# Load order of the first transfers, and a new order of the prologue, in an attention and feed-forward layer on 8 cores

## What was changed

1. SyncE issues the two loads of the other rows ahead of the first head's weights (`raw[0]`).
2. `scale` of own tile 1 goes from ScalarE to VectorE, so that ScalarE scales no own tile; of the other rows' tiles 4 to 7, ScalarE scales 4 and 5 (before: 5 and 6).
3. The rest of the expert weights (`split 4`) is taken by VectorE instead of GpSimd, behind the four scales.
4. `split 0` (rounding of the first head's weights on ScalarE, their rest on GpSimd) stands behind the turnings of the own tiles.
5. The second inverse root (`norm 1`) is started by Ln and Exp on ScalarE, as the first was, in place of a chain on VectorE alone.
6. The rest of the prologue's list is reordered: copies of own columns (`own`), splits of the up-projection, warm turnings and PSUM banks. A new kind of step, `exhigh`, is written, but no list has one, so it emits nothing.

```diff
 PROLOGUE = [
-    ("norm", 0, 0, None), ("split", 4, 0, "pool"), ("scale", 0, 0, "dve"), ("split", 0, 0, "pool"), ("scale", 0, 1, "act"),
-    ("scale", 0, 2, "dve"), ("scale", 0, 3, "dve"), ("xturn", 0, 0, 3), ("xturn", 0, 1, 5), ("xturn", 0, 2, 1), ("xturn", 0, 3, 4),
-    ("own", 0, 3, "pool"), ("warm", 0, 0, 0), ("warm", 0, 1, 2), ("norm", 0, 1, None), ("warm", 0, 2, 0), ("expert", 0, 0, 3),
-    ("own", 0, 0, "pool"), ("scale", 0, 4, "dve"), ("split", 5, 0, "pool"), ("warm", 0, 3, 0), ("scale", 0, 5, "act"), ("expert", 0, 1, 4),
-    ("expert", 0, 2, 1), ("scale", 0, 7, "dve"), ("scale", 0, 6, "act"), ("own", 0, 1, "pool"), ("split", 5, 1, "pool"),
-    ("expert", 0, 3, 7), ("qk", 0, 2, 6), ("qk", 0, 0, 5), ("xturn", 0, 4, 4), ("xturn", 0, 5, 1), ("split", 5, 2, "pool"),
-    ("own", 0, 2, "act"), ("split", 2, 0, "dve"), ("split", 5, 3, "dve"), ("up", 0, 0, 3), ("up", 0, 1, 7), ("qk", 0, 1, 1),
...
+    ("norm", 0, 0, None), ("scale", 0, 0, "dve"), ("scale", 0, 1, "dve"), ("scale", 0, 2, "dve"), ("scale", 0, 3, "dve"),
+    ("split", 4, 0, "dve"), ("warm", 0, 0, 1), ("warm", 0, 1, 0), ("xturn", 0, 0, 3), ("xturn", 0, 1, 6), ("xturn", 0, 2, 1),
+    ("xturn", 0, 3, 4), ("warm", 0, 2, 0), ("warm", 0, 3, 5), ("expert", 0, 0, 3), ("split", 0, 0, "pool"), ("own", 0, 2, "pool"),
+    ("own", 0, 0, "act"), ("split", 5, 0, "pool"), ("norm", 0, 1, None), ("expert", 0, 1, 4), ("expert", 0, 2, 3), ("scale", 0, 7, "dve"),
+    ("scale", 0, 6, "dve"), ("split", 5, 1, "dve"), ("expert", 0, 3, 7), ("scale", 0, 4, "act"), ("scale", 0, 5, "act"),
+    ("split", 2, 0, "pool"), ("qk", 0, 2, 6), ("qk", 0, 0, 5), ("own", 0, 3, "pool"), ("xturn", 0, 4, 4), ("xturn", 0, 5, 1),
+    ("split", 5, 2, "dve"), ("split", 5, 3, "pool"), ("up", 0, 0, 3), ("up", 0, 1, 7), ("own", 0, 1, "pool"), ("hid", 0, 0, None),
...
 ]
...
             sp.dma_start(eg_raw, eg_w).then_inc(s_eg, 16)
-            sp.dma_start(raw[0], w[0, 0]).then_inc(s_first[0], 16)
             for a in range(2):
                 rest = x[BLOCK:P].rearrange("p (t a) d -> p a t d", a=2)[:, a]
                 sp.dma_start(others[a * BLOCK:(a + 1) * BLOCK], rest).then_inc(s_others, 16)
+            sp.dma_start(raw[0], w[0, 0]).then_inc(s_first[0], 16)
             sp.dma_start(up_half(prob[:, 0:KT * INTER], 0), up_half(up_w, 0)).then_inc(s_upraw[0], 16)
...
-                elif (kind, i) == ("norm", 0):
-                    log, root = own_log()
+                elif kind == "norm":
+                    ts = slice(i * QT, i * QT + QT)
                     act.wait_ge(s_bias, 2)
-                    act.wait_ge(s_moments, 1)
-                    act.activation(log, moments[:, 0:QT, 1], ACT.Ln, bias=root_bias[:, 0:1], scale=LN_SCALE).then_inc(s_root, 1)
-                    act.wait_ge(s_root, 1)
-                    act.activation(root, log, ACT.Exp, bias=root_bias[:, 1:2], scale=-0.5).then_inc(s_root, 1)
+                    act.wait_ge(s_moments, i + 1)
+                    act.activation(tmp[:, ts], moments[:, ts, 1], ACT.Ln, bias=root_bias[:, 0:1], scale=LN_SCALE).then_inc(s_root, 1)
+                    act.wait_ge(s_root, 2 * i + 1)
+                    act.activation(guess[:, ts], tmp[:, ts], ACT.Exp, bias=root_bias[:, 1:2], scale=-0.5).then_inc(s_root, 1)
...
-                    if i == 0:
-                        own_deviations(dve, link)
-                    else:
-                        deviations_by_dve(dve, link, i)
+                    deviations_with_act(dve, link, i)
```

More of the change, by code:

```diff
@@ L72 @@
-    ("expert", 0, 2, 1), ("scale", 0, 7, "dve"), ("scale", 0, 6, "act"), ("own", 0, 1, "pool"), ("split", 5, 1, "pool"),
-    ("expert", 0, 3, 7), ("qk", 0, 2, 6), ("qk", 0, 0, 5), ("xturn", 0, 4, 4), ("xturn", 0, 5, 1), ("split", 5, 2, "pool"),
-    ("own", 0, 2, "act"), ("split", 2, 0, "dve"), ("split", 5, 3, "dve"), ("up", 0, 0, 3), ("up", 0, 1, 7), ("qk", 0, 1, 1),
-    ("hid", 0, 0, None), ("hid", 0, 1, None), ("up", 0, 2, 5), ("up", 0, 3, 7), ("hid", 0, 2, None), ("hid", 0, 3, None), ("up", 1, 0, 6),
@@ L76 @@
[L76 to L87, removed]
@@ L88 @@
-    ("flip", 2, 1, None), ("flip", 2, 2, None), ("exp", 2, 2, None), ("pv", 0, 3, None), ("exp", 2, 3, None), ("flip", 2, 3, None),
+    ("norm", 0, 0, None), ("scale", 0, 0, "dve"), ("scale", 0, 1, "dve"), ("scale", 0, 2, "dve"), ("scale", 0, 3, "dve"),
+    ("split", 4, 0, "dve"), ("warm", 0, 0, 1), ("warm", 0, 1, 0), ("xturn", 0, 0, 3), ("xturn", 0, 1, 6), ("xturn", 0, 2, 1),
+    ("xturn", 0, 3, 4), ("warm", 0, 2, 0), ("warm", 0, 3, 5), ("expert", 0, 0, 3), ("split", 0, 0, "pool"), ("own", 0, 2, "pool"),
@@ new lines @@
+    ("qk", 0, 1, 1), ("up", 0, 2, 5), ("hid", 0, 1, None), ("hid", 0, 2, None), ("up", 0, 3, 3), ("hid", 0, 3, None),
+    ("split", 6, 0, "pool"), ("v", 0, 0, 4), ("up", 1, 0, 6), ("v", 0, 1, 7), ("exp", 0, 0, None), ("scores", 0, 0, None),
+    ("scores", 0, 1, None), ("flip", 0, 0, None), ("flip", 0, 1, None), ("weights", 1, 0, None), ("exp", 0, 1, None), ("v", 0, 2, 3),
+    ("up", 1, 1, 6), ("exp", 0, 2, None), ("split", 1, 0, "pool"), ("scores", 0, 2, None), ("v", 0, 3, 4), ("down", 0, 0, 7),
@@ new lines @@
+    ("exp", 0, 3, None), ("scores", 0, 3, None), ("hid", 1, 0, None), ("flip", 0, 2, None), ("flip", 0, 3, None), ("weights", 1, 2, None),
+    ("down", 0, 1, 5), ("up", 1, 2, 1), ("up", 1, 3, 6), ("hid", 1, 1, None), ("hid", 1, 2, None), ("hid", 1, 3, None), ("qk", 1, 0, 1),
+    ("weights", 1, 1, None), ("qk", 1, 1, 5), ("qk", 1, 2, 4), ("qk", 2, 0, 3), ("qk", 2, 1, 7), ("qk", 2, 2, 5), ("scores", 1, 0, None),
+    ("beta", 0, 0, None), ("scores", 1, 1, None), ("flip", 1, 0, None), ("exp", 1, 0, None), ("exp", 1, 1, None), ("down", 1, 2, 3),
@@ new lines @@
+    ("part", 0, 0, None), ("scores", 1, 2, None), ("part", 0, 1, None), ("exp", 1, 2, None), ("exp", 1, 3, None), ("exp", 2, 0, None),
+    ("scores", 1, 3, None), ("flip", 1, 1, None), ("flip", 1, 2, None), ("flip", 1, 3, None), ("down", 1, 3, 5), ("scores", 2, 0, None),
+    ("scores", 2, 1, None), ("weights", 2, 0, None), ("fin", 0, 0, None), ("exp", 2, 1, None), ("pv", 0, 0, None), ("pv", 0, 1, None),
+    ("qk", 3, 0, 3), ("part", 0, 2, None), ("qk", 3, 1, 7), ("scores", 2, 2, None), ("scores", 2, 3, None), ("flip", 2, 0, None),
@@ L89 @@
+    ("pv", 0, 2, None), ("flip", 2, 1, None), ("part", 0, 3, None), ("part", 0, 4, None), ("part", 0, 5, None), ("exp", 2, 2, None),
+    ("exp", 2, 3, None), ("qk", 3, 2, 4), ("flip", 2, 2, None), ("flip", 2, 3, None), ("pv", 0, 3, None),
 ]
@@ L152, with begun, expert_bank @@
 STEPS = all_steps()
+def begun(i):
+    return any(step[:3] == ("exhigh", 0, i) for step in STEPS)
+def expert_bank(i, where):
+    early = [step[3] for step in STEPS if step[:3] == ("exhigh", 0, i)]
+    return early[0] if early else where
 def layer_kernel(nc, x, x_own, w, up_w, down_w, eg_w, causal, gamma, beta, out):
@@ L226, in layer_kernel @@
         s_const = sem("constants_made")
-        s_bias, s_root = sem("root_biases_made"), sem("first_root_by_act")
+        s_bias, s_root = sem("root_biases_made"), sem("root_by_act")
         s_moments, s_rstd, s_offset = sem("moments_made"), sem("rstd_made"), sem("offset_made")
@@ L393, in deviations, with deviations_with_act @@
             return times_sum(r, t, 1.5 ** 2, r)
[L395 to L401, removed]
+        def deviations_with_act(dve, link, half):
+            ts = slice(half * QT, half * QT + QT)
+            h, t, u, made = (bank(SMALL_BANK, (4 * half + n) * NT, QT) for n in range(4))
+            g = guess[:, ts]
@@ L402, in own_deviations @@
             link(dve.tensor_scalar(h, moments[:, ts, 1], EPS, -0.5, ALU.add, ALU.mult))
-            dve.wait_ge(s_root, 2)
+            dve.wait_ge(s_root, 2 * half + 2)
             link(dve.tensor_tensor(t, h, g, ALU.mult))
-            link(dve.tensor_tensor(s, t, g, ALU.mult))
-            dve.scalar_tensor_tensor(out=made, in0=s, scalar=1.5, in1=g, op0=ALU.add, op1=ALU.mult)
-            dve.scalar_tensor_tensor(out=rstd[:, ts], in0=s, scalar=1.5, in1=g, op0=ALU.add, op1=ALU.mult).then_inc(s_rstd, 1)
@@ L408, in own_deviations @@
[L408 to L427, removed]
@@ L428, in deviations_by_dve @@
+            link(dve.tensor_tensor(u, t, g, ALU.mult))
+            dve.scalar_tensor_tensor(out=made, in0=u, scalar=1.5, in1=g, op0=ALU.add, op1=ALU.mult)
+            dve.scalar_tensor_tensor(out=rstd[:, ts], in0=u, scalar=1.5, in1=g, op0=ALU.add, op1=ALU.mult).then_inc(s_rstd, 1)
             dve.wait_ge(s_rstd, half + 1)
@@ L625, in _ @@
                     free[where] = (s_vlo, 3 * n + i + 1) if i < 3 else (s_vtail, n + 1)
+                elif kind == "exhigh":
+                    take(where)
+                    pe.wait_ge(s_xthi, i + 1)
+                    pe.wait_ge(s_eghi, 1)
+                    for k in range(KT):
+                        pe.matmul(bank(where, 0, GW), xq_hi[:, k, i * P:(i + 1) * P], eg_hi[:, k, :], start=k == 0, stop=False)
+                    free[where] = (s_exread, i + 1)
```

(19 more changed lines are left out.)

## The program it belongs to

```python
xn = layernorm(x)                                  # x: (4, 1024, 256)
q, k, v = xn @ Wq, xn @ Wk, xn @ Wv                # 16 heads of 128
p = softmax(where(causal, q k^T / sqrt(128), -inf))
attn = (p @ v) @ Wo
h = square(relu(xn @ up_w)); shared = h @ down_w   # 1024 inner columns
y = shared + (xn @ expert_weight) * sum(top2(xn @ gate_w))
out = x + attn + layernorm(y) * gamma + beta
```

## Where the time went without the edit

| | |
|---|---|
| median of 3 runs | 296.79 us (295.96 to 298.21) |
| profiled execution | 296.12 us; span of its slowest core, core 3, 294.3 us |
| spans of cores 0 to 7 | 290.7, 293.2, 291.4, 294.3, 291.9, 293.6, 294.1, 294.0 us |
| mean granted clock, cores 0 to 7 | 0.999, 0.998, 0.998, 0.994, 1.000, 0.991, 0.998, 0.994 |
| busy on core 3 | TensorE 97%, VectorE 74%, ScalarE 64%, GpSimd 57% |
| chain that ended last | TensorE 87%, SyncE's queue 4%, DMA 4% |

### One profiled run, no edit

The page is one execution under the profiler, slowest core; times in us unless marked ns, Lnnn a source line. Parts: engine busy times, 40 slices in busy tenths (PEclk is TensorE's granted clock), DMA queues, the critical chain, the costliest instruction groups (busy, mean ns, idle before and its releaser), DMA issues.

```text
span 294.3 us, 5468 instructions; the slowest of 8 cores (290.7 to 294.3 us)
## 1 busy us (share of the span) xinstructions
PE 286.5 (97%) x1811; PEld 260.8 (89%) x1811; DVE 217.5 (74%) x486; ACT 187.1 (64%) x390; POOL 168.6 (57%) x185
## 2 busy tenths in 40 slices
PE   7699999999999999999999999999999999999995
PEld 7599999898989898989899898989898989898994
DVE  3686583666889588877977787778686878586784
ACT  2467855654766766576757585858575847576752
POOL 1646875594295968286836684486638562737010
PEclk9899999999999999999999999999999999999999
DMA  6918212443363536245533545263525251516101
GB/s 159 267 32 214 101 37 69 106 112 88 93 166 105 145 95 158 88 123 129 147 106 100 149 127 126 68 184 101 145 63 158 72 139 39 128 40 162 37 2 71
DMA packets 24572, 32.75 MB, mean 111 GB/s; under 512 B 4576, under 2 KB 21088, under 8 KB 24416
## 3 DMA queue, kind: packets, MB, share of 16 engines
q1 hardware_dynamic: 22304, 25.06, 32.2%
q0 software_dynamic: 2240, 7.34, 9.6%
HBM read 12.20 MB, written 0.52 MB: 43 GB/s over the span
## 4 chain that ended last, share of the span: by engine, by line
PE 87%; SPq 4%; DMA 4%; ACT 2%; issue 1%; POOL 0%; DVE 0%; DVEq 0%; ACTq 0%
PE ps L567 84%; SPq L466 4%; DMA w_raw_or_others<-w 3%; PE ps L712 2%; DMA xq_eg_or_moved<-blocks_or_down_raw 1%; ACT up_or_pT L736 1%; PE ps L678 1%; ACT prob_or_up_raw L822 1%; PE ps L593 1%; POOL up_or_pT L497 0%; DVE acc_y L1004 0%; SPq L436 0%; ACT w_hi L736 0%; ACT acc_y L782 0%; DVEq L156 0%
## 5 line engine op out<-in xcount | busy, mean ns | idle before, releaser
L497 POOL TENSOR_TENSOR up_or_pT<-xq_eg_or_moved,up_or_pT 128x512 fp32r<-128x512 f32 (+2 forms) x42 | 41.8, 1021 | 34.0 <-ACT up_or_pT L736 33.9
L497 POOL TENSOR_TENSOR w_lo<-w_raw_or_others,w_hi 128x512 fp32r<-128x512 f32 x31 | 40.1, 1297 | 33.2 <-ACT w_hi L736 33.1
L822 ACT ACTIVATE prob_or_up_raw<-ps,neg_max 128x256 f32<-128x256 f32 (+1 forms) x64 | 50.6, 791 | 11.0 <-DVE neg_max L961 10.9
L961 DVE CUSTOM_DVE_ANT_0 ps<-ps,mask 128x256 f32<-128x256 f32 (+1 forms) x64 | 52.4, 836 | 5.8 <-PE ps L567 4.8
L497 POOL TENSOR_TENSOR up_or_pT<-down_or_moved,up_or_pT 128x512 fp32r<-128x512 f32 (+2 forms) x42 | 42.1, 1017 | 17.8 <-ACT up_or_pT L736 17.6
L736 ACT ACTIVATE qk_hi<-ps 128x512 fp32r<-128x512 f32 x48 | 28.7, 597 | 29.8 <-PE ps L567 28.5
L916 DVE TENSOR_TENSOR qk_lo<-ps,qk_hi 128x512 fp32r<-128x512 f32 x32 | 22.0, 691 | 26.1 <-ACT qk_hi L736 26.1
L567 PE MATMUL ps<-w_lo,xT_hi 128*128 128x256 f32 x128 | 37.4, 292 | 0.0
L567 PE MATMUL ps<-xT_hi,w_hi 128*128 128x512 f32 x92 | 36.4, 396 | 0.0
L567 PE MATMUL ps<-w_hi,xT_lo 128*128 128x256 f32 x128 | 36.3, 284 | 0.0
L567 PE MATMUL ps<-xT_hi,w_lo 128*128 128x512 f32 x92 | 36.2, 394 | 0.0
(11 more groups left out here) (140 smaller groups left out, 642.7 us busy)
## 6 DMA issues: line engine op xcount, KB each, us to landing
xq_eg_or_moved<-blocks_or_down_raw SPq DMA_DIRECT2D x128, 80.0 KB, 2.3
down_or_moved<-blocks_or_relu SPq DMA_DIRECT2D x112, 80.0 KB, 2.1
w_raw_or_others<-w POOLq DMA_DIRECT2D x28, 256.0 KB, 3.5
w_raw_or_others<-w SPq DMA_DIRECT2D x4, 256.0 KB, 7.8
prob_or_up_raw<-up_w SPq DMA_DIRECT2D x2, 512.0 KB, 10.1
blocks_or_down_raw<-down_w SPq DMA_DIRECT2D x1, 1024.0 KB, 7.1
acc_y<-x_own SPq DMA_DIRECT2D x2, 256.0 KB, 3.7
w_raw_or_others<-x SPq DMA_DIRECT2D x2, 256.0 KB, 8.3
```

What stands on the lines that cost most here:

```text
L497: return pool.tensor_tensor(dst, raw, high.bitcast(F32), ALU.subtract)
L822: act.activation(prob_at(i), sc_cols(i), ACT.Exp, bias=neg_max[:, at:at + 1], scale=-1.0, accum_out=prob_sum[:, at:at + 1]).then_inc(s_exp, 1)
L961: dve.tensor_tensor_reduce(out=sc_cols(i), in0=sc_cols(i), in1=mask[:, S - 2 * P * (i + 1):S], scale=1.0, scalar=MASKED, op0=ALU.add, op1= ...
```

## A guess before measuring

TensorE, busy in 97% of the span, was taken as the bound, with slow cores' late start setting the time: QK from 16.7 to 15.0 us gains 1.7 us, so 296.79 - 1.7 gives 295.1 us, range 293.6 to 296.7.

## On the chip

The edit saved 0.51% of the run time.

| | before | after |
|---|---|---|
| median of 19 runs each | 296.82 us (295.83 to 298.32) | 295.34 us (294.28 to 296.71) |
| ratio, with its 95% interval | | 0.9949 [0.9934, 0.9965] |
| profiled execution, span of its slowest core | 296.12 us, 294.3 us (core 3) | 295.33 us, 293.5 us (core 6) |
| first QK matmul, cores 0 to 7 | 13.33, 14.57, 13.69, 16.70, 13.51, 16.32, 14.85, 16.05 us | 13.22, 15.53, 14.37, 13.19, 13.62, 13.15, 14.28, 13.02 us |
| first up-projection matmul, cores 0 to 7 | 17.02, 18.25, 17.39, 20.29, 17.95, 19.90, 18.54, 19.63 us | 17.00, 19.17, 18.02, 17.16, 17.26, 16.78, 17.93, 17.36 us |

What follows compares the result with a forecast made beforehand.

Steps and rivals of the forecast that it cites:

- What bounded the start: Before own tile 1, ScalarE waits for the first head's weights (9.96 us on core 3), making core 3 some 3 us late.
- The size of the new wait for the weights: Ahead of QK on slow cores: weights land by about 13.0 us, QK at 15.0, 1.1 us turned into waiting.
- that row: Timeline entry of core 3 before the change, read as showing the other rows there at 13.03 us.
- The root by ScalarE and the moved splits fall under TensorE's work: Second root and reordered splits in the prologue: claimed hidden behind TensorE's work; no size given.
- On core 0 nearly nothing: Gain on core 0, whose weights were there at 7.71 us and QK possible at about 13.4: nearly none.
- A stall of 1 us between 15 and 40 us: Part of the slower way: reordered VectorE and GpSimd queue stalls 1 us; with a clock loss of 1.7 us, 297.8 us.

Runs made afterwards that it cites:

- both halves: Kernel before, with own tile 1 on VectorE, first weights' rounding behind turnings, second root by Ln/Exp, tiles 4-5 on ScalarE, 6-7 on VectorE; ratio 0.9963 [0.9938, 0.9989].

## Afterwards

### Why the time was right and part of its reasons wrong

The median went from 296.82 to 295.34 us, ratio 0.9949 [0.9934, 0.9965]; 295.1 us was forecast, a gain of 1.7 us against 1.5 measured. **The main cause** is that the own tiles no longer wait for the first head's weights, and that the other rows are then ready in time, because VectorE scales them while GpSimd is idle. The first half is shown by an experiment: with all of the change but that part, and the old load order, the ratio was 0.9986 [0.9963, 1.0009], and with the part in, still with the old load order, it was 0.9945 [0.9927, 0.9963], 1.2 us shorter. That this half isn't all is shown too: with the own tiles' part alone (tile 1 scaled on VectorE, the rounding of the weights put behind the turnings) the ratio was 0.9991 [0.9952, 1.0029], and its five executions, 295.81 to 298.06 us, all lie above the ten of the changed kernel with the old load order, 294.75 to 295.58 us. What the second half consists of is read from the traces and not tested alone. With both halves but the old order of the later steps the ratio was 0.9963 [0.9938, 0.9989], which can't be told from either side.

- **What bounded the start: right.** It was said that ScalarE waits for the first head's weights in front of own tile 1, that this makes some cores 3 us late, and that TensorE's work starts earlier by that. On core 3 the first QK matmul came at 13.19 us in place of 16.70, and the granted clock from 12 to 16 us was 1.00 in place of 0.57: the idle time of about 2.3 us in front of the turnings is gone, and the lower clock (1.2 of 2.4 GHz) with it. With the own tiles' part alone QK came at 13.76 us on core 3; the remaining 0.6 us fits the rest of the expert weights, which VectorE takes in 0.71 us where GpSimd took 1.31 us, but no run moved this step alone. The Trainium skill, page "TensorE: Matmul & The Clock Gate", section "What's actually happening", names these two states of the array's clock and says that how busy the array has been lately decides between them; the traces agree in part. Before the change the window from 12 to 16 us has a granted clock of 0.57, 0.57 and 0.67 on cores 3, 5 and 7, after 2.3, 2.0 and 0.9 us of waiting in front of the turnings; but cores 1 and 6, which waited 1.5 and 1.8 us, kept 1.00, and so did core 0 after 3.0 us when only the load order was changed.

- **The size of the new wait for the weights: wrong.** The step took 13.03 us, the start of the statistics on the other rows, as the time at which these rows were there, and put the weights behind them at 13.0 and QK at 15.0, with 1.1 us of waiting. But that row names no transfer as what ended an idle time; VectorE had just finished the rests of the turned own tiles (1.09 us from 12.03), so it bounds the landing from above only. After the change the weights were there at 10.98 us on core 3, and QK started at 13.19 right behind the experts: that wait is zero on all eight cores, and the gain at QK on core 3 is 3.5 us, twice the 1.7 forecast. The load order itself shows no net gain: with the old order in the changed kernel the ratio was 0.9945, and the new order alone in the kernel before gave 1.0044 [1.0014, 1.0075], 1.3 us slower, with QK at 15.3 to 17.4 us on all eight cores behind the later weights.

- **"The root by ScalarE and the moved splits fall under TensorE's work": wrong.** Once QK is early, the next thing that TensorE waits for is the other rows, so these steps do count. With the own tiles' part alone, three cores stood 0.9 to 1.2 us in front of the turning of the other rows and three more 0.4 to 0.9 us within it, and the same part with the other rows loaded first gave 1.001 [0.9973, 1.0047]. In that last kernel the root was ready by 14.2 to 15.0 us, no later than after the full change (14.8 to 17.2 us), yet the up-projection started at 18.1 to 19.6 us in place of 16.8 to 19.2: VectorE's scale of an other tile, 0.40 us alone, took up to 3.56 us beside GpSimd's casts and subtractions, and on each of the six cores that kept the full clock at least one took over 1.1 us. In the full change all sixteen such scales took 0.40 or 0.41 us, where the reordered list leaves GpSimd idle (on core 3 from 15.99 to 16.91 us). By these traces the moved splits and copies matter more than the root. Started by Ln and Exp, it gains little: from the means and variances to the last value of the root step it took 16.70 - 14.50 = 2.2 us on core 0 with the old chain, and 15.18 - 13.16 = 2.0 us on core 3 and 1.7 us on core 6 with the new one. ScalarE also scales tiles 4 and 5, which are turned first, so that VectorE's reads of the expert results no longer stand between them. What each of these steps brings wasn't taken apart by a run.

- **"On core 0 nearly nothing": the start was right, the span was not.** Its QK moved by 0.1 us, and its span went from 290.7 to 291.7 us. Gaps of TensorE between the up-projection and 50 us grew from 0.1 to 0.2 us to about 1.0 us on it; the largest, 0.3 us, is head 1's QK waiting for its PSUM bank until the last square of the up-projection is taken out of it. A stall of 1 us between 15 and 40 us had been named, but only as the way to a slower kernel; small gaps of 0.6 to 1.0 us in all are there on every core. They were in part paid for by a stall near 65 us that went (0.92 us of idle time on two cores of the kernel before, at most 0.3 us after).

- **From one core to the time: not one for one, and the match at 295 is luck.** QK came 3.5 us earlier on core 3 and its span fell by 2.8 us, but the time only by 1.5 us, because the slowest core is another one now. In the profiled execution core 1 had its second pair of own tiles only at 7.11 us, where VectorE had waited 3.01 us for the transfer, and its QK started at 15.53. Cores 4 to 7 ran for about 5 us from 24.4 to 25.0 us on at a granted clock of 0.81, with TensorE busy throughout, which costs them 0.5 to 0.9 us (an estimate, from 0.133 us for a matmul in place of 0.120). Their mean clock was below 1 in all 19 executions of the changed kernel (0.988 to 0.997) and 0.996 to 1.000 in the ten with the old load order; the cause of this stays open. A gain at QK forecast at half its size, and these losses left out of the sum, met at 295.

### What to carry to other kernels

In an in-order queue, a step that waits for a transfer should stand behind everything that doesn't need that transfer; the same load was there by 7.4 us on one core and at 9.9 us on another, and the time is that of the unluckiest core. When such a wait is taken away, look at once for the next thing that the bound engine needs: the part that removed the wait brought no gain clear of the noise by itself (0.9991 [0.9952, 1.0029]), and 0.4% inside the reordered kernel (0.9945 beside 0.9986). When that next thing is made by VectorE, look at what GpSimd does at the same time, not only at how long the step takes alone. A row that starts late shows when its data was there only if its idle time is put down to the transfer; else it is no more than an upper bound.

### What was not expected of the hardware

The same VectorE instruction, a `TENSOR_SCALAR` of 128x256 from SBUF to SBUF, took 0.40 us when it ran alone, and 2.12 us (from 15.80 us) on core 6 of the kernel with both halves and the old list. Both are in a pair of 2.44 us, which the view of that line gives as 2117 and 401 ns. GpSimd ran a cast of 0.60 us from 15.94 us and, without a pause, a subtraction of 1.26 us, both on SBUF, and the scale ended at 17.92 us, 0.15 us after the second of them; it wasn't let in between the two. Beside four such instructions in a row, in the kernel with the own tiles' part and the other rows loaded first, it took 3.56 us and ended 0.16 us after the last. A subtraction on VectorE with both inputs in SBUF likewise took 1.78 us in place of 0.68 us on core 0 after the change, starting 0.05 us after one of 1.28 us on GpSimd:

```profile
19.73 1.28 POOL L484 TENSOR_TENSOR up_or_pT<-prob_or_up_raw,up_or_pT 128x512 fp32r<-128x512 f32 x1
19.78 1.78 DVE L895 TENSOR_TENSOR up_or_pT<-prob_or_up_raw,up_or_pT 128x512 fp32r<-128x512 f32 x1
```

The Trainium skill, page "SBUF — State Buffer", section "Who interferes with whom", describes this as a lock: VectorE and GpSimd share a pair of ports, and whichever of the two issues first holds it for its whole instruction while the other is blocked. The traces agree that VectorE's instruction lasts until GpSimd's has ended, with 0.68 + 1.28 = 1.96 us as the bound of the last case against 1.78 measured. On the order they agree in part: the scale of 2.12 us starts 0.14 us before the cast in the trace and waited all the same. So a step put on GpSimd beside VectorE work on SBUF can cost TensorE time (1.39 and 2.33 us of idle time in the first two cases) although neither engine is full.
